# Building two adjacency matrices from sorted edges: two static block slots a window, the third in the dynamic loop, weighted rows of the loop on ScalarE, one instruction block for edges and sets

## The edit

SLOTS goes from 3 to 2, so a set has 6 static pairs in place of 9 (the last set, with one window, 2); the third block of a window goes through the loop. In the loop VectorE makes two one-hots a window and ScalarE the weighted rows; the loop's buffers are two. One of a set's static weightings is done by VectorE. The two phases are one block without the barrier between them; the picks are in the order low, key, weight. The steps of the first layer norm (aggregate, square root, reciprocal, shift) move from the next phase into this one.

```diff
-SLOTS = 3
+SLOTS = 2
-    E_more = room("column_onehot_more", [EB, SET, COLUMNS], F32)
+    E_more = room("column_onehot_more", [EB, 2, SET, COLUMNS], F32)
...
# vector
...
-            s.mark(v.tensor_single_scalar(g.extra[:, :], most[:, :], 0.0, ALU.max))
+            at.counted = s.then(v.tensor_single_scalar(g.extra[:, :], most[:, :], 0.0, ALU.max))
...
+                v.wait_ge(low_made, n + 1)
+                for q in range(pairs - HERE, pairs):
+                    w, u = n * SET + q // SLOTS, q % SLOTS
+                    v.tensor_scalar(LW[:, n % RING, q, :], L[:, n % RING, q, :], g.pair_w[:, w, u:u + 1], None,
+                                    ALU.mult).then_inc(weighted_here, 1)
+                v.reg_mov(need, m)
                 with v.Fori(0, extra[n % LOAD]) as k:
-                    v.load(first, g.firsts[0:1, n * SET:(n + 1) * SET])
-                    v.wait_ge(more_used, v.snap(m))
-                    for j in range(SET):
-                        v.tensor_scalar(E_more[:, j, :], ...)
-                        v.tensor_scalar(L_more[:, j, :], ...)
-                        ins = v.tensor_scalar(LW_more[:, j, :], g.lows[0:EB, :],
-                                              g.by_block[:, 1, bass.ds(b + SLOTS, 1)],
-                                              g.by_block[:, 2, bass.ds(b + SLOTS, 1)], ALU.is_equal, ALU.mult)
+                    lo = load_first(v, first, n)
+                    v.wait_ge(more_used, v.snap(need))
+                    for j in range(pairs // SLOTS):
+                        b = lo[j] + k
+                        v.tensor_scalar(L_more[:, n % 2, j, :], ...)
+                        ins = v.tensor_scalar(E_more[:, n % 2, j, :], ...)
                     ins.then_inc(more_made, 1)
...
+                if n == DEV_SET - 1:
+                    s.mark(v.tensor_scalar(g.eps0[:, :], g.eps0[:, :], 1.0, None, ALU.add))
+                    v.wait_ge(stat, NT)
+                    for t in range(NT):
+                        v.bn_aggr(g.meanvar[:, t, :], g.stats[:, t, :]).then_inc(var, 1)
...
# tensor
...
                 with t.Fori(0, extra[n % LOAD]) as k:
-                    t.wait_ge(more_made, t.snap(m))
-                    for j in range(SET):
-                        t.matmul(piece(n, 0, j), ones_of(L_more[:, j, :]), ones_of(E_more[:, j, :]),
+                    t.wait_ge(more_weighted, t.snap(m))
+                    for j in range(pairs // SLOTS):
+                        t.matmul(piece(n, 0, j), ones_of(L_more[:, n % 2, j, :]), ones_of(E_more[:, n % 2, j, :]),
                                  start=False, stop=False, skip_group_check=True)
-                        ins = t.matmul(piece(n, 1, j), LW_more[:, j, :], E_more[:, j, :],
+                    for j in range(pairs // SLOTS):
+                        ins = t.matmul(piece(n, 1, j), LW_more[:, n % 2, j, :], E_more[:, n % 2, j, :],
                                        start=False, stop=False, skip_group_check=True)
                     ins.then_inc(more_used, 1)
...
# scalar
...
-                for q in range(SET_PAIRS):
+                for q in range(pairs - HERE):
...
+                with a.Fori(0, extra[n % LOAD]) as k:
+                    lo = load_first(a, first, n)
+                    a.wait_ge(more_made, a.snap(m))
+                    for j in range(pairs // SLOTS):
+                        b = lo[j] + k
+                        ins = a.activation(LW_more[:, n % 2, j, :], L_more[:, n % 2, j, :], ACT.Copy,
+                                           scale=g.by_block[:, 2, bass.ds(b + SLOTS, 1)])
+                    ins.then_inc(more_weighted, 1)
+                    a.reg_add(m, m, 1)
```

More of the change, by code:

```diff
@@ L38 @@
 ND = 1280
-SLOTS = 3
+SLOTS = 2
 SET_PAIRS = SET * SLOTS
+WINDOWS = -(-N // WIN)
 COLUMNS = NT * WIN
@@ L185, in halves, with phase_adjacency @@
     return ap.rearrange("p (q h) -> p q h", h=2)
-def phase_edges(nc, sem, g):
+def phase_adjacency(nc, sem, g):
+    RING = 3
+    LOAD = 9
     room = Room(nc, g.scratch_at)
@@ L208, in phase_edges @@
     most = room("most_extra", [1, NSETS], F32)
+    E = room("column_onehot", [EB, RING, SET_PAIRS, COLUMNS], F32)
+    L = room("low_onehot", [EB, RING, SET_PAIRS, 128], F32)
+    LW = room("low_weighted", [EB, RING, SET_PAIRS, 128], F32)
+    E_more = room("column_onehot_more", [EB, 2, SET, COLUMNS], F32)
+    L_more = room("low_onehot_more", [EB, 2, SET, 128], F32)
+    LW_more = room("low_weighted_more", [EB, 2, SET, 128], F32)
+    xT = room("x_T", [128, KD, TR], F32)
+    assert room.next <= 212800
     at = Record()
@@ L212, in phase_edges @@
     src_loaded = sem("e_src_loaded")
-    w_loaded = sem("e_w_loaded")
     small_loaded = sem("e_small_loaded")
@@ L216, in phase_edges @@
     later_loaded = sem("e_later_loaded")
[L217 to L223, removed]
+    turned = sem("e_turned")
+    EXTENTS, BLOCKS_OF, FIRSTS, BOUNDS, LOW_PICKED, KEY_PICKED, WEIGHT_PICKED, VECS_TURNED = range(1, 9)
+    pair_copied = sem("e_pair_copied")
+    LOW_COPIED, WEIGHT_COPIED = 1, 2
+    low_made = sem("a_low_made")
+    column_made = sem("a_column_made")
+    weighted = sem("a_weighted")
+    weighted_here = sem("a_weighted_by_vector")
+    used = sem("a_used")
+    more_made = sem("a_more_made")
+    more_weighted = sem("a_more_weighted")
+    more_used = sem("a_more_used")
+    summed = sem("a_summed")
+    drained = sem("a_drained")
+    stat = sem("a_stat")
+    var = sem("a_var")
+    dev = sem("a_dev")
+    x_turned = sem("a_x_turned")
+    x_copied = sem("a_x_copied")
+    x_gated = sem("a_x_gated")
+    TILE_SET = {2 + 2 * i: i for i in range(NT)}
+    GATE_SET = {3 + 2 * i: i for i in range(NT)}
+    VECS_SET = 1
+    DEV_SET = max(TILE_SET) + 2
+    HERE = 1
     later_loads = [
@@ L238, in phase_edges, with picked, pairs_of, bank @@
     ]
-    def picked(which):
-        bank = (4, 5, 7)[which]
+    PICK_LOW, PICK_KEY, PICK_WEIGHT, ROWS, VECS = 5, 4, 7, 6, 6
+    def picked(bank):
         return g.psum[0:EB, bank, 0:SLOTS * NW]
+    def pairs_of(n):
+        return min(SET, WINDOWS - n * SET) * SLOTS
+    def bank(n, which):
+        return g.psum[:, 2 * (n % RING) + which, 0:SET * COLUMNS]
+    def piece(n, which, j):
+        return g.psum[:, 2 * (n % RING) + which, j * COLUMNS:(j + 1) * COLUMNS]
+    def ones_of(ap):
+        return ap.bitcast(BF16)[:, 1::2]
+    def load_extra(eng, regs, n):
+        eng.load(regs, g.extra[0:1, n:n + LOAD])
+        return [eng.snap(r, min_val=0, max_val=NB) for r in regs]
+    def load_first(eng, regs, n):
+        eng.load(regs, g.firsts[0:1, n * SET:(n + 1) * SET])
+        return [eng.snap(r, min_val=0, max_val=NB - 1) for r in regs]
     with nc.Block() as block:
@@ L250, in _ @@
             sp.dma_start(g.edge_consts[:, :], g.consts_d[:, C_COL:C_Q]).then_inc(tables_loaded, 16)
-            sp.dma_start(wraw[:, :], g.edge_weight.rearrange("(q e) -> q e", q=EQ)).then_inc(w_loaded, 16)
+            sp.dma_start(wraw[:, :], g.edge_weight.rearrange("(q e) -> q e", q=EQ)).then_inc(tables_loaded, 16)
             for to, of in later_loads:
@@ L279, in _ @@
                                    ALU.mult, ALU.add))
-            s.mark(v.tensor_single_scalar(high_i[:, :], scaled_i[:, :], SRC_SHIFT, ALU.logical_shift_right))
+            s.then(v.tensor_single_scalar(high_i[:, :], scaled_i[:, :], SRC_SHIFT, ALU.logical_shift_right))
+            s.mark(v.scalar_tensor_tensor(out=keylow[:, 1, :], in0=high_i[:, :], scalar=-float(TR),
+                                          in1=raw_i[:, 0, :], op0=ALU.mult, op1=ALU.add))
             s.then(v.scalar_tensor_tensor(out=part_key[:, :], in0=win_i[:, :], scalar=float(KEY - WIN),
                                           in1=raw_i[:, 1, :], op0=ALU.mult, op1=ALU.add))
[L283 to L289, removed]
+            at.keyed = s.mark(v.scalar_tensor_tensor(out=keylow[:, 0, :], in0=high_i[:, :], scalar=float(WIN),
+                                                     in1=part_key[:, :], op0=ALU.mult, op1=ALU.add))
+            v.wait_ge(tables_loaded, 32)
+            v.wait_ge(turned, EXTENTS)
             ext = g.psum[0:NW, 1, 0:2 * NB].rearrange("w (a b) -> w a b", a=2)
@@ L303, in _ @@
                                                     in1=lohi[:, 0:1], op0=ALU.add, op1=ALU.subtract))
-            v.wait_ge(firsts_spread, 1)
+            v.wait_ge(turned, FIRSTS)
             shape = [EQ, 2 * SLOTS, NW]
@@ L310, in _ @@
                 g.slot_at[0:EQ, :].unsqueeze(2).to_broadcast(shape), ALU.is_equal))
-            v.wait_ge(blocks_turned, 1)
+            v.wait_ge(turned, BOUNDS)
+            s.mark(v.tensor_copy(g.firsts[:, :], g.psum[0:1, ROWS, 0:NW]))
+            s.then(v.tensor_reduce(most[:, :], g.psum[0:1, ROWS, NW:2 * NW].rearrange("o (g j) -> o g j", j=SET),
+                                   X, ALU.max))
+            at.counted = s.then(v.tensor_single_scalar(g.extra[:, :], most[:, :], 0.0, ALU.max))
@@ L313, in _ @@
```

(173 more changed lines are left out.)

3 lines of the change are left out of this document (removed).

## The program it belongs to

```
N, D, EDGES = 1250, 512, 20000        # dst is sorted, src is random
x = x + gnn0(layernorm(x), (src, dst))                  # agg = segment_sum(x[src], dst)
x = x + ffn0(layernorm(x))
x = x + gnn1(layernorm(x), edge_weight, weight, src, dst)   # agg = segment_sum(x[dst] * w, src)
x = x + tree_ffn(layernorm(x))
```

## The kernel as it stood

| | before |
|---|---|
| time, median of 3 runs | 2270.31 us (2269.02 to 2270.53) |
| profiled execution, its own time | 2269.76 us |
| span of its records | 2268.0 us |
| TensorE busy over the span | 2174.9 us (96%) |
| VectorE busy | 1573.0 us (69%) |
| ScalarE busy | 1102.2 us (49%) |
| 25 to 155 us: TensorE, VectorE, ScalarE busy of 130 | 126.2, 125.1, 94.2 us |
| mean granted TensorE clock | 0.978 of full |

### Profiler output for the unedited kernel

One profiled execution on the slowest core, in us unless ns is written; L12 is line 12 of the kernel. 1 busy time (PEld: TensorE's weight loads), 2 busy tenths in 40 slices (PEclk: granted clock), 3 DMA queues, 4 the chain that ended last, 5 costly groups with the idle time before them and its releaser, 6 DMA issues.

```text
span 2268.0 us, 30591 instructions
## 1 busy us (share of the span) xinstructions
PE 2174.9 (96%) x10819; PEld 1906.7 (84%) x10819; DVE 1573.0 (69%) x2695; ACT 1102.2 (49%) x2073; POOL 544.0 (24%) x986
## 2 busy tenths in 40 slices
PE   7989997679899999999999999999999999999999
PEld 7989995449668888888888888888888888888888
DVE  7983447555486777777766777777767777777665
ACT  4775235244354455555445445555445455554443
POOL 0002000120122223322332223322332233323320
PEclk9999997689999999999999999999999999999999
DMA  2000102250011111111111111111111111111111
GB/s 63 2 2 19 56 1 103 83 167 1 28 42 38 38 59 40 38 38 51 47 38 42 38 56 38 43 38 54 45 38 38 39 59 38 38 43 55 38 38 55
DMA packets 71021, 101.36 MB, mean 45 GB/s; under 512 B 5847, under 2 KB 41255, under 8 KB 70871
## 3 DMA queue, kind: packets, MB, share of 16 engines
q1 hardware_dynamic: 67523, 93.70, 13.1%
q0 software_dynamic: 3040, 5.19, 0.7%
q10 hardware_dynamic: 308, 0.51, 0.1%
HBM read 91.64 MB, written 7.74 MB: 44 GB/s over the span
## 4 chain that ended last, share of the span: by engine, by line
PE 74%; DVE 0%; ACT 0%; DMA 0%; issue 0%
PE psum L611 24%; PE psum L612 24%; PE psum L613 24%; PE psum L2204 1%; PE psum L2097 0%; PE psum L2087 0%; DMA w_raw<-in_w 0%; DVE w_lo L2259 0%; ACT w_forms_hi L1939 0%; PE psum L2104 0%; ACT w_hi L1948 0%; DVE x_rows L2351 0%; ACT f_rows L605 0%; DVE x_rows L2383 0%; DVE stats L569 0%
## 5 line engine op out<-in xcount | busy, mean ns | idle before, releaser
L611 PE MATMUL psum<-w_hi,hidden_hi 128*125 128x512 f32 x1280 | 503.8, 394 | 2.5 <-issue 2.4
L613 PE MATMUL psum<-w_hi,hidden_lo 128*125 128x512 f32 x1280 | 504.4, 394 | 0.0
L612 PE MATMUL psum<-w_lo,hidden_hi 128*125 128x512 f32 x1280 | 504.3, 394 | 0.0
L612 PE MATMUL psum<-x_forms_lo,w_forms_hi 128*128 128x418 f32 x1260 | 445.5, 354 | 0.0
L2351 DVE SCALAR_TENSOR_TENSOR x_rows<-psum,leaf_by_token,x_rows 125x512 f32<-125x512 f32 x320 | 233.8, 747 | 254.3 <-PE psum L613 254.3
L1977 ACT ACTIVATE hidden<-psum 128x418 f32<-128x418 f32 x315 | 161.7, 513 | 488.5 <-PE psum L613 486.3
L1880 POOL TENSOR_TENSOR w_forms<-w_raw 128x128 f32<-128x128 f32 x189 | 104.5, 580 | 1129.5 <-PE psum L613 583.8
L611 PEld LDWEIGHTS psum<-w_hi,hidden_hi 128*125 128x125 f32 x1280 | 237.4, 185 | 60.7 <-issue 4.8
L613 PEld LDWEIGHTS psum<-w_hi,hidden_lo 128*125 128x125 f32 x1280 | 236.7, 185 | 58.9
L612 PEld LDWEIGHTS psum<-w_lo,hidden_hi 128*125 128x125 f32 x1280 | 237.1, 185 | 54.1
L2324 DVE TENSOR_TENSOR hidden_lo<-hidden,hidden_hi 128x418 fp32r<-128x418 f32 (+1 forms) x384 | 255.6, 690 | 23.8 <-ACT hidden_hi L1999 23.8
(11 more groups left out here) (363 smaller groups left out, 3516.8 us busy)
## 6 DMA issues: line engine op xcount, KB each, us to landing
w_raw<-in_w SPq DMA_DIRECT2D x127, 512.0 KB, 3.7
expert_raw<-in_experts SPq DMA_DIRECT2D x8, 1024.0 KB, 5.7
expert_results_d<-expert_results SPq DMA_DIRECT2D x16, 160.0 KB, 4.7
c_rows_d<-c_rows SPq DMA_DIRECT2D x10, 250.0 KB
x_rows<-in_x SPq DMA_DIRECT2D x5, 448.0 KB
W_raw<-in_gnn_W SPq DMA_DIRECT2D x4, 512.0 KB, 3.7
W_raw<-in_gnn_W SPq DMA_DIRECT2D x1, 2048.0 KB, 9.4
b_by_token<-in_b SPq DMA_DIRECT2D x8, 256.0 KB, 4.0
```

What stands on the lines that cost most here:

```text
L611: t.matmul(out, stat[0], mov[0], start=start, stop=False, skip_group_check=again)
L612: t.matmul(out, stat[0], mov[1], start=False, stop=False, skip_group_check=again)
L613: return t.matmul(out, stat[1], mov[0], start=False, stop=stop, skip_group_check=again)
```

## On the chip

New time over old: 0.9923, so faster.

| | before | after |
|---|---|---|
| median | 2270.08 us (2269.02 to 2270.53) | 2252.23 us (2250.46 to 2255.12) |
| ratio | | 0.9923, 95% interval 0.9906 to 0.9940 |
| profiled execution, span | 2269.76 us, 2268.0 us | 2255.12 us, 2252.7 us |
| start of the first static matmul of set 0 | 22.51 us | 16.07 us |
| end of the last matmul of the sets | 164.21 us | 150.75 us |

The kernel became 17.9 us faster.

The account below looks back on a forecast made before the run. TensorE was taken as the new bound of the adjacency stage. Stage -30 + 6 - 10 + 8 = -26 us, ahead of it -4 us, behind it -2 us: -32 us, giving 2238 us, range 2226 to 2253.

Parts of the forecast that it names:

- The loop runs at least once whatever its count: Adjacency stage: the loop body ran 27 times for 27 sets, so the third block moves into an iteration already paid for.
- Three pairs less a set on TensorE: Adjacency sets: TensorE loses 3 of 12 pairs a set, 1.1 us a set, 30 us in all.
- VectorE's slack with it: Adjacency stage: about 10 us of TensorE slack in the 142 us, also released by the change.
- the handoff: Adjacency loop: passing work from VectorE to ScalarE to TensorE, for which 8 us of the gain were kept back.
- where 46 stood: Adjacency stage: VectorE sheds 46 us of work, from fewer static pairs and the loop's weighted rows.
- Second iterations: Adjacency loop: some 5 sets with a window meeting four blocks run it twice, 1.2 us each, +6 us.
- The strongest way to the other side: Adjacency loop: iterations wait through three engines with two buffers, 1.4 us a set (38 us), kernel 2276 us; slower: chance 0.03.
- Head: Ahead of the adjacency stage: barrier and register load come earlier, pick matmuls have 162 instead of 243 columns, -4 us.
- tail: Behind the adjacency stage: the norm's own steps leave the stretch after the barrier, -2 us.

## Afterwards

### Why the prediction was right in its direction and half off in its size

Forecast was 32 us faster (2238 us); the kernel became 17.9 us faster (2252.2 us), inside the range of 2226 to 2253 us, at its edge. That it fell inside is in part luck: two of its four executions (2253.9 and 2255.1 us) lie above the range, and the price that was wrong was partly made up by gains larger than forecast ahead of the sets and in them.

Below, "the sets" is the time from the first static matmul of set 0 to the end of the last matmul of the last set, in the profiled execution.

The main cause of the outcome, a gain of 17.9 us and not of 32: four of the 27 sets hold a window that meets four blocks and so run the loop twice, and the second iteration waits for TensorE to have used the first one's buffer. Held at one iteration a set, the kernel took 2226.3 us; with all the work, but with a buffer of its own for the second iteration, it took 2234.3 us; as changed, 2252.2 us. The wait and what follows it cost 18 us (21.0 us in the sets of the profiled executions, of which the changed kernel's was its slowest), as much as the whole change won.

- *The loop runs at least once whatever its count, so the third block is free there.* Right. The kernel before ran the loop's body 27 times in 27 sets though only four sets have a window of four blocks; the changed kernel has 91 one-hots for 26 x 3 + 1 + 4 x 3 windows, and with one iteration a set the sets take 106.3 us in place of 141.7 us.
- *Three pairs less a set on TensorE, 30 us, and VectorE's slack with it 10 us, less 8 us for the handoff: -32 us without the second iterations.* A little low, and close because errors offset: with one iteration a set it is 141.7 - 106.3 = 35.4 us. TensorE's busy time fell by 34.0 us (137.7 to 103.7) where 30 stood; about 2.2 us of that are six more pairs gone from the last set, which now has one window in place of three (an estimate, at the prediction's 0.36 us a pair). Its idle time within the sets was only 4.1 us, not 10, and fell to 2.6 us. The handoff, for which 8 us were kept back, shows 0.8 us of waiting. VectorE lost 37 us of busy time there (134.3 to 97.1) where 46 stood, which no longer mattered, as TensorE was the bound.
- *Second iterations, 5 sets at 1.2 us, +6 us.* This is the step that failed. The number of sets was about right (4). The price was taken as TensorE's work alone. With the work and no wait it is 113.7 - 106.3 = 7.4 us for four; with the wait it is 28.4 us, 7.1 us each. The missing 21.0 us are 8.8 us more of TensorE idle (four idle times of 2.68 us, less other idle time that went) and 12.2 us more of it busy with the same 931 matmuls, at half clock for about 10 us behind three of the four. The wait alone, put into the kernel with one iteration a set and with no second iteration, cost 22.2 us, with 11.3 us of waiting in it; so the clock's part is the stall's doing, not the extra work's.
- *The strongest way to the other side: every iteration waits in a chain with two buffers, 1.4 us a set.* The chain was right and its place wrong. Across sets two buffers are enough (0.8 us of waiting with one iteration a set). Within a set there is only one, since the buffer goes by the set's parity. The loop's body on VectorE ends with `v.reg_add(need, m, 1)`, a line that the diff above does not show: behind the first iteration the wait becomes stricter. Followed from there, a second iteration has VectorE's three windows (45.20 to 46.52 us, 1.3 us), ScalarE's three weightings (1.0 us) and 0.4 us between the engines, the measured 2.7 us.
- *Head -4 us, tail -2 us.* Right in kind: -6.4 us and -2.3 us. The first set's matmuls began at 16.07 us in place of 22.51 us. At three slots, with picks and first one-hots as wide as before, they began at 17.18 us, so the narrower ones are worth 1.1 us together and the single block with its new order 5.3 us (register load and barrier are not told apart); behind the sets 3.6 us stand where 5.9 us stood.
- Sum of the parts in the profiled executions: -6.4 (head) - 35.4 (fewer pairs, VectorE relieved) + 7.4 (second iterations' work) + 21.0 (their wait) - 2.3 (tail) = -15.7 us; the rest of the span is 0.5 us longer, and the spans differ by 15.3 us. The medians differ by 17.9 us, as the profiled execution of the changed kernel was its slowest.

What the two slots themselves won, net, is nothing: the changed kernel at three slots took 2251.7 us, 0.9925 of before against 0.9923 at two. At three slots, where no set needs a second iteration, moving the weightings (the loop's rows to ScalarE, one static pair to VectorE) was worth 6.0 us (2257.8 us with the weightings as before) and what else the change holds about 11 us: 5.0 us ahead of the sets, 3.9 us in them, of which 2.8 us are the shorter last set, and 2.3 us behind them. With two slots and no wait the sets take 113.7 us, 18.1 us less than the 131.8 us at three; the wait adds 21.0 us and takes that back.

### What to carry to other kernels

When work moves from a static part into a loop of variable count, price the iteration that few groups need by its latency through all engines and not by its busy time: read what its buffer index depends on, and whether a second pass through the loop has a buffer of its own. An idle time of the matmul engine inside a dense stretch can cost more than its length: here 11.3 us of waiting in four pieces cost 22.2 us, since the clock fell behind them. A loop whose body the trace shows running once even where its count is zero is paid for in every group; work put there is nearly free, up to its first iteration. And look at the last, partly filled group: making only the windows it holds was worth 2.8 us here.

### What the runs showed of the hardware

TensorE's clock fell from 2.4 to 1.2 GHz (granted clock 1.00 to 0.50) at idle times of only 2.7 us in a stage where it was otherwise full, and came back some 10 us later: the 12 f32 matmuls of a set took 1.83 us and then 3.48 us. It did not fall each time. In the changed kernel the idle time that ended at 93.17 us left it at 1.00, while those that ended at 47.70, 64.18 and 126.23 us did not:

```profile
90.00:95.00 5.00, 2.33 (x22) 2.04 (x21) 4.25 (x13) 2.87 (x9) 0.00 (x0) 1.00 0.00 0
95.00:100.00 5.00, 5.00 (x48) 4.92 (x46) 4.92 (x14) 4.52 (x14) 0.00 (x0) 1.00 0.02 5
...
125.00:130.00 5.00, 3.77 (x19) 3.66 (x20) 4.91 (x23) 4.50 (x14) 0.00 (x0) 0.58 0.00 2
130.00:135.00 5.00, 5.00 (x25) 4.88 (x25) 4.92 (x11) 4.08 (x13) 0.00 (x0) 0.50 0.02 5
```

Nor was it always 10 us: with the four waits alone it was at half for 3 to 10 us behind each. With a buffer of its own for the second iteration it was at half for about 3.4 us behind an idle time of 1.16 us, while one of 1.08 us in the changed kernel, which ended at 111.28 us, left it at 1.00.

The four executions of the changed kernel fall in two pairs, 2255.12 and 2253.88 us at a mean granted clock of 0.971, and 2250.57 and 2250.46 us at 0.975 and 0.976. The times differ by 3.3 to 4.7 us, near the 5 us lost in one stretch of 10 us at half clock; but one such stretch moves the mean over 2253 us by 0.002 only, and the pairs differ by 0.004 to 0.005. Only one execution of the four has a trace here, so the cause of the two pairs stays open.

The Trainium skill, page "TensorE: Matmul & The Clock Gate", Part 1, says that the clock has two states, 1.2 and 2.4 GHz, that "the default state is throttled, and activity releases the throttle", and that the number of slow matmuls at a kernel's start varies from run to run. The trace agrees with the two levels: the stretches stand at 0.50 or 1.00, or at a mean of the two where the clock changed within them. Its variation shows here within one execution: equal idle times of 2.68 us ended at either level.
